# Quantized tiles of a feed-forward stage turned by DMA transposes instead of TensorE

**Profiler page.** One profiled execution on the slowest core, in us unless ns is written; L12 is line 12 of the kernel. 1 busy time (PEld: TensorE's weight loads), 2 busy tenths in 40 slices (PEclk: granted clock), 3 DMA queues, 4 the chain that ended last, 5 costly groups with the idle time before them and its releaser, 6 DMA issues. The chain is left out here.

```text
span 2225.3 us, 58497 instructions
## 1 busy us (share of the span) xinstructions
PE 2124.3 (95%) x21537; PEld 1485.9 (67%) x21560; DVE 1909.2 (86%) x4323; ACT 1372.9 (62%) x3891; POOL 1042.6 (47%) x1539
## 2 busy tenths in 40 slices
PE   5899999999999999999999999999999998868998
PEld 3576777777777777777777777777777765744544
DVE  8999988888889898989898989898999885467786
ACT  5566666666666667676776767766656554214665
POOL 2546454544445454545354545454535352125554
PEclk9999999999999999999999999999999999888999
DMA  5122333333333234433343443332232222140000
GB/s 140 51 70 75 85 84 82 85 85 86 85 81 85 71 84 95 95 87 95 90 95 92 94 94 95 94 76 67 61 68 52 58 52 55 28 168 6 22 22 29
DMA packets 455177, 169.17 MB, mean 76 GB/s; under 512 B 378310, under 2 KB 433894, under 8 KB 454380
## 3 DMA queue, kind: packets, MB, share of 16 engines
q1 hardware_dynamic: 454892, 165.43, 30.7%
HBM read 83.30 MB, written 56.90 MB: 63 GB/s over the span
## 5 line engine op out<-in xcount | busy, mean ns | idle before, releaser
L1494 DVE SCALAR_TENSOR_TENSOR d_y<-bank,d_cw,d_y 128x508 f32<-128x508 f32 (+2 forms) x576 | 421.8, 732 | 9.5 <-ACT d_y L1256 1.3
L853 POOL TENSOR_SCALAR d_ms<-d_sso 128x4 f32<-128x4 f32 x64 | 14.6, 228 | 524.9 <-ACT d_junk L1395 524.9
L800 POOL TENSOR_TENSOR d_Gm<-cst,gh 128x512 f16<-128x512 f32 x128 | 131.1, 1045 | 189.3 <-DVE d_ohl L1661 189.3
L1667 DVE SCALAR_TENSOR_TENSOR x<-bank,x 128x512 f32<-128x512 f32 x128 | 88.1, 689 | 139.6 <-PE bank L1067 139.6
L836 POOL TENSOR_TENSOR d_V<-d_tok,d_kinv 128x640 f32<-128x640 f32 (+1 forms) x128 | 109.7, 878 | 176.6 <-DVE d_prod L1583 170.1
L1263 ACT ACTIVATE d_th<-d_y 128x512 f32<-128x512 f32 x192 | 121.4, 632 | 113.6 <-DVE d_y L1500 88.9
L1256 ACT ACTIVATE d_y<-bank,d_cw 128x512 f32<-128x512 f32 x192 | 131.0, 683 | 66.1 <-PE bank L919 63.7
L883 POOL TENSOR_SCALAR d_K<-d_tok,d_Em 128x96 f32<-128x96 f32 x256 | 156.0, 624 | 0.1
L1305 ACT ACTIVATE d_tok<-bank 128x384 f32<-128x384 f32 x256 | 125.7, 491 | 39.4 <-PE bank L935 35.6
L1385 ACT ACTIVATE d_Dl<-bank 128x384 f32<-128x384 f32 x128 | 62.3, 491 | 123.5 <-PE bank L1043 123.5
L1380 ACT ACTIVATE d_thg<-bank 128x384 f32<-128x384 f32 x128 | 62.2, 486 | 119.7 <-PE bank L1031 119.7
(11 more groups left out here) (337 smaller groups left out, 6542.1 us busy)
## 6 DMA issues: line engine op xcount, KB each, us to landing
normed<-d_ohl SPq DMA_DIRECT2D x64, 384.0 KB, 3.7
lt_blocks<-d_LT SPq DMA_DIRECT2D x64, 256.0 KB, 2.9
d_fw<-turned_gate_w SPq DMA_DIRECT2D x32, 256.0 KB, 3.1
d_X<-x_blocks SPq DMA_DIRECT2D x128, 64.0 KB, 2.4
d_XT<-x_blocks SPq DMA_DIRECT2D x128, 64.0 KB, 2.4
d_fw<-turned_val_w SPq DMA_DIRECT2D x32, 256.0 KB, 3.2
d_fw<-turned_out_w SPq DMA_DIRECT2D x32, 256.0 KB, 2.7
d_st<-in_L_attn_Wg_dram SPq DMA_DIRECT2D x16, 384.0 KB, 4.0
```

The lines of the kernel that those rows point to most:

```text
L800: nc.gpsimd.tensor_tensor(Gm[:, w, :, :], over(U, 1, B), over(gh[:, w, n, :], 2, P), ALU.mult).then_inc(s["Gm_ready"], 1)
L1494: nc.vector.scalar_tensor_tensor(out=yy[:, :, tap:], in0=pp[:, :, 0:P - tap], scalar=cw[:, ds(st.kp, 1), t, 3 - tap], in1=yy[:, :, tap:], ...
L1667: nc.vector.scalar_tensor_tensor(out=xs, in0=bank[(6, 5, 7, 4)[i]][:, :], scalar=1.0 / (SO * SW), in1=xs, op0=ALU.mult, op1=ALU.add).then_ ...
```

**Starting point.**

| | before |
|---|---|
| median of three runs | 2225.74 us |
| the profiled execution's own time | 2227.09 us |
| its span in the trace | 2225.3 us |
| TensorE matmuls busy | 2124.3 us (95%) |
| VectorE busy | 1909.2 us (86%) |
| ScalarE busy | 1372.9 us (62%) |
| GpSimd busy | 1042.6 us (47%) |
| window 2140 to 2200 us: TensorE / VectorE / ScalarE / GpSimd busy | 59.63 / 47.43 / 39.25 / 35.80 us |
| the same window: granted TensorE clock, share of DMA | 1.00, 0.05 |

**Reference program.**

```python
def bit_linear(x, w, b):
    scale_x = 127.0 / jnp.clip(jnp.max(jnp.abs(x), axis=-1, keepdims=True), 1e-05, None)
    x_dq = jnp.clip(jnp.round(x * scale_x), -128.0, 127.0) / scale_x
    gamma_w = jnp.clip(jnp.mean(jnp.abs(w)), 1e-05, None)
    w_dq = jnp.clip(jnp.round(w / gamma_w), -1.0, 1.0) * gamma_w
    return jnp.einsum('bsd,hd->bsh', x_dq, w_dq) + b

x = x + ffn(layernorm(x))
# ffn: gate = silu(bit_linear(x, gate_w, gate_b)); val = bit_linear(x, val_w, val_b)
#      bit_linear(gate * val, out_w, out_b), hidden width 2048
```

**Patch.** The input of a tile and its scale parts now lie side by side in one SBUF tile (`hs`), and one DMA transpose from SBUF to SBUF turns both into `hsT`. Each half of the quantized activations is turned by a DMA transpose of its own, and `aq` has two buffers. SyncE's queue issues all of them, with the stores of the output, in a fixed order. TensorE and ScalarE still turn the input of the first tile and the activations of the last one. The input's transposition is issued in the same iteration as before; the waits are changed to the new semaphores.

```diff
+        hs = fb("hs", [P, D + P], BF16)
+        hq, s6 = hs[:, 0:D], hs[:, D:D + P]
+        hsT = [fb(f"hsT{p}", [P, KC + 1, P], BF16) for p in range(2)]
+        hqT = [tile[:, 0:KC, :] for tile in hsT]
+        s6T = [tile[:, KC, :] for tile in hsT]
-        aq = fb("aq", [P, FF], BF16)
+        aq = [fb(f"aq{p}", [P, FF], BF16) for p in range(2)]
...
+        def turned_in(t):
+            return 16 * t + 2 if t >= 0 else 0
...
-            for t in range(NT):
+            def turn_h(t):
+                sp.wait_ge(ffn["hq_ready"], t + 1)
+                sp.wait_ge(ffn["split_link"], 4 * t + 4)
+                past(sp, ffn["val_done"], (t - 1) * FB)
+                sp.dma_start_transpose(hsT[t % 2][:, :, :], hs[:, :]).then_inc(ffn["hT_ready"], 16)
+
+            def turn_a(t, h):
+                sp.wait_ge(ffn["aq_ready"], 2 * t + h + 1)
+                past(sp, ffn["out_done"], t)
+                sp.dma_start_transpose(aqT[:, h * 8:(h + 1) * 8, :], aq[t % 2][:, h * HF:(h + 1) * HF]).then_inc(ffn[f"aqT_in{h}"], 16)
+
+            def store(t):
                 sp.wait_ge(ffn["out_ready"], t + 1)
                 sp.dma_start(io["out"].rearrange("b t d -> (b t) d")[row[t] * P:(row[t] + 1) * P], outt[t % 2][:, :]).then_inc(stored[t % 2], 16)
+
+            for u in range(NT + 2):
+                if u + 1 < NT:
+                    turn_h(u + 1)
+                if 0 < u < NT:
+                    turn_a(u - 1, 0)
+                    turn_a(u - 1, 1)
+                if u > 1:
+                    store(u - 2)
...
@@ TensorE, output(t)
-                    if k % 8 == 0:
-                        pe.wait_ge(ffn["aqT_ready"], 2 * t + k // 8 + 1)
+                    if k % 8 == 0 and t < NT - 1:
+                        pe.wait_ge(ffn[f"aqT_in{k // 8}"], 16 * t + 16)
+                    elif k % 8 == 0:
+                        pe.wait_ge(ffn["aqT_ready"], k // 8 + 1)
...
@@ TensorE, loop over u
-                if u + 1 < NT:
-                    turn_h(u + 1)
-                if last:
+                    hidden(u, 3)
+                if u == NT:
                     turn_a(u - 1, 0)
-                if now:
-                    hidden(u, 3)
-                if last:
                     turn_a(u - 1, 1)
...
@@ ScalarE, loop over u
-                if nxt:
-                    turned_h(u + 1)
-                if last:
-                    turned_a(u - 1, 0)
                 if now:
                     silu(u, 3)
-                if last:
+                if u == NT:
+                    turned_a(u - 1, 0)
                     turned_a(u - 1, 1)
...
@@ VectorE, quantize(t) and, in the same way, GpSimd's split(t)
-                past(v, ffn["hT_done"], t)
+                past(v, ffn["hT_done"], min(t, 1))
+                past(v, ffn["hT_ready"], turned_in(t - 1))
...
@@ VectorE, quantize_a(t, h)
-                past(v, ffn["aqT_done"], 2 * t - 1 + h)
+                past(v, ffn[f"aqT_in{h}"], 16 * (t - 1))
```

More of the change, by code:

```diff
@@ L1826, in stage_sets_and_ffn @@
         hr = fb("hr", [P, D])
-        hq = fb("hq", [P, D], BF16)
-        hqT = [fb(f"hqT{p}", [P, KC, P], BF16) for p in range(2)]
+        hs = fb("hs", [P, D + P], BF16)
[3 more added lines that the diff above has]
+        s6T = [tile[:, KC, :] for tile in hsT]
         g4 = [fb(f"g4{p}", [P, 4]) for p in range(2)]
-        s6 = fb("s6", [P, P], BF16)
         s2 = fb("s2", [P, 2])
-        s6T = [fb(f"s6T{p}", [P, P], BF16) for p in range(2)]
         fs = [fb(f"fs{p}", [P, 2]) for p in range(3)]
@@ L1843, in stage_sets_and_ffn @@
         f_names = """frstd_ready norm_link hn_ready hr_ready hq_ready fs_ready split_link hT_done hT_ready gate_done val_done silu_ready zv_ready
-            prod_ready act_link scale_ready fo_ready round_ready aq_ready aqT_done aqT_ready xo_ready out_done out_ready""".split()
+            prod_ready act_link scale_ready fo_ready round_ready aq_ready aqT_done aqT_ready aqT_in0 aqT_in1 xo_ready out_done out_ready""".split()
         ffn = {name: fsem(name) for name in f_names}
@@ L1883, in _ @@
             nc.gpsimd.memset(grow[:, :], 0.0).then_inc(s["made"], 1)
-            nc.gpsimd.memset(s6[:, :], 0.0).then_inc(s["made"], 1)
+            nc.gpsimd.memset(s6, 0.0).then_inc(s["made"], 1)
             nc.gpsimd.tensor_copy(idb[:, :], ident).then_inc(s["made"], 1)
@@ L1908, in split @@
                 pool.wait_ge(ffn["hn_ready"], t + 1)
-                past(pool, ffn["hT_done"], t)
+                past(pool, ffn["hT_done"], min(t, 1))
+                past(pool, ffn["hT_ready"], turned_in(t - 1))
                 if t == 0:
@@ L1984, in turn_h @@
                 pe.wait_ge(ffn["split_link"], 4 * t + 4)
-                past(pe, ffn["hT_ready"], 2 * t)
                 turned = bank[7][:, :].bitcast(BF16)
@@ L1988, in turn_h @@
                     nc.tensor.transpose(turned[:, k * P:(k + 1) * P], hq[:, k * P:(k + 1) * P], idb[:, :])
-                nc.tensor.transpose(turned[:, D:D + P], s6[:, :], idb[:, :]).then_inc(ffn["hT_done"], 1)
+                nc.tensor.transpose(turned[:, D:D + P], s6, idb[:, :]).then_inc(ffn["hT_done"], 1)
             def hidden(t, f):
                 if f == 0:
-                    pe.wait_ge(ffn["hT_ready"], 2 * t + 2)
+                    pe.wait_ge(ffn["hT_ready"], turned_in(t))
                 fsl = slice(f * 512, (f + 1) * 512)
@@ L1999, in hidden @@
                     nc.tensor.matmul(bank[f % 2][:, :], hqT[t % 2][:, k, :], wgT[:, k, fsl], start=(k == 0), stop=False)
-                nc.tensor.matmul(bank[f % 2][:, :], s6T[t % 2][:, :], grow[:, fsl], start=False, stop=True).then_inc(ffn["gate_done"], 1)
+                nc.tensor.matmul(bank[f % 2][:, :], s6T[t % 2], grow[:, fsl], start=False, stop=True).then_inc(ffn["gate_done"], 1)
                 past(pe, ffn["zv_ready"], t * FB + f - 1)
@@ L2009, in turn_a @@
                 pe.wait_ge(ffn["aq_ready"], 2 * t + h + 1)
-                past(pe, ffn["aqT_ready"], 2 * t - 1 + h)
                 for k in range(8):
-                    last = nc.tensor.transpose(bank[(6, 4)[h]][:, :].bitcast(BF16)[:, k * P:(k + 1) * P], aq[:, (h * 8 + k) * P:(h * 8 + k + 1) * P], idb[:, :])
+                    last = nc.tensor.transpose(bank[(6, 4)[h]][:, :].bitcast(BF16)[:, k * P:(k + 1) * P], aq[t % 2][:, (h * 8 + k) * P:(h * 8 + k + 1) * P], idb[:, :])
                 last.then_inc(ffn["aqT_done"], 1)
@@ L2075, in turned_h @@
                 past(a, ffn["hT_done"], t + 1)
-                past(a, ffn["val_done"], (t - 1) * FB)
                 turned = bank[7][:, :].bitcast(BF16)
                 nc.scalar.activation(hqT[t % 2][:, :, :].rearrange("p k t -> p (k t)"), turned[:, 0:D], ACT.Copy).then_inc(ffn["hT_ready"], 1)
-                nc.scalar.activation(s6T[t % 2][:, :], turned[:, D:D + P], ACT.Copy).then_inc(ffn["hT_ready"], 1)
+                nc.scalar.activation(s6T[t % 2], turned[:, D:D + P], ACT.Copy).then_inc(ffn["hT_ready"], 1)
             def silu(t, f):
@@ L2094, in turned_a @@
             def turned_a(t, h):
-                a.wait_ge(ffn["aqT_done"], 2 * t + h + 1)
+                a.wait_ge(ffn["aqT_done"], h + 1)
                 past(a, ffn["out_done"], t)
@@ L2204, in quantize @@
                 v.wait_ge(ffn["hr_ready"], t + 1)
-                past(v, ffn["hT_done"], t)
-                nc.vector.tensor_scalar(hq[:, :], hr[:, :], ROUND, 127.0, ALU.subtract, ALU.min).then_inc(ffn["hq_ready"], 1)
+                past(v, ffn["hT_done"], min(t, 1))
+                past(v, ffn["hT_ready"], turned_in(t - 1))
+                nc.vector.tensor_scalar(hq, hr[:, :], ROUND, 127.0, ALU.subtract, ALU.min).then_inc(ffn["hq_ready"], 1)
             def value(t, f):
@@ L2239, in quantize_a @@
                 v.wait_ge(ffn["round_ready"], 2 * t + h + 1)
-                past(v, ffn["aqT_done"], 2 * t - 1 + h)
-                nc.vector.tensor_scalar(aq[:, hsl], zg[t % 2][:, hsl], ROUND, 127.0, ALU.subtract, ALU.min).then_inc(ffn["aq_ready"], 1)
+                past(v, ffn[f"aqT_in{h}"], 16 * (t - 1))
+                nc.vector.tensor_scalar(aq[t % 2][:, hsl], zg[t % 2][:, hsl], ROUND, 127.0, ALU.subtract, ALU.min).then_inc(ffn["aq_ready"], 1)
             def result(t):
```

**Predicted.** TensorE was taken to bound the feed-forward loop; 1.2 us of transposes less 0.2 us allowance, over 15 iterations, gave 15 us off, hence 2211 us predicted, range 2203 to 2234.

**Effect.** The kernel now needs 0.67% less time.

The changed kernel takes 2213.36 us (median of five runs, 2210.02 to 2214.72) against 2226.34 us for the kernel before (five runs beside it). The ratio is 0.9933, 95% interval 0.9922 to 0.9944; by the two medians, 13 us less.

What follows compares the result with a forecast made beforehand.

Steps and rivals of the forecast that it cites:

- 15 x (1.2 - 0.2) = 15 us: Feed-forward loop: 15 iterations each save 1.2 us of TensorE transposes, less 0.2 us per tile allowed for losses.
- TensorE is the limit, and its transposes are the gain: Feed-forward loop: of 12.39 us per iteration, 52 matmuls need 11.2 us; the other 1.2 us are 21 transposes.
- ScalarE's copies are not on the path: Feed-forward loop: the ScalarE copies that go, and the last tile's that stay, were claimed off the path; no gain counted.
- DMA latency fits, but narrowly: Replacement transposes: 3 to 4 us against 5.4 us for the input, 4 to 4.5 against 5.7 for the activations' second half.
- both of its terms: Transpose latency of 3 to 4 us (five blocks) or 4 to 4.5 (eight); late store taking 1 to 2 us from 5.4.
- The output store comes late behind the activations' transpose: SyncE's queue: the store stands behind the second activation transpose and may land 1 to 2 us later, delaying GpSimd's residual add.
- The 0.2 us per tile held back as a loss: Feed-forward loop: allowance of 0.2 us per tile for the later store and VectorE's smaller slack.
- the 18 us that 15 iterations could give: Feed-forward loop: taking the transposes off TensorE in 15 iterations saves at most 18 us.

**Why the prediction was right.**

The prediction was 2211 us; 2213.36 was measured. By the two traces, the feed-forward stage itself gave 15.05 us, where 15 x (1.2 - 0.2) = 15 us were forecast.

- **TensorE is the limit, and its transposes are the gain: right, and the main cause.** Before, an iteration took 12.39 us, of which 52 matmuls of 512 columns at 0.215 us apart are 11.2 us and 21 transposes at 0.056 us are the rest. After, it takes 11.26 us. With 21 dummy transposes put back on TensorE, while DMA transposes still deliver the data and ScalarE stays relieved, it takes 12.40 us, and the kernel 2226.76 us, 0.9998 of before. With only the input turned by DMA, 5 of the 21 are gone and the period is 12.11 us; with only the activations turned by DMA, 16 are gone and it is 11.50 us. Both follow 0.056 us for each transpose.

- **ScalarE's copies are not on the path: right before the change, not quite after it.** With TensorE's transposes in place, relieving ScalarE gave nothing (12.40 us). With them gone, copies put back on ScalarE made the period 11.51 instead of 11.26 us. The chain there: VectorE computes the activation scale, ScalarE rounds the first half and then applies SiLU to the second gate step, and the fourth step's gate weights wait for that bank. The changed kernel's loads already wait 0.36 us for this SiLU.

- **DMA latency fits, but narrowly: right; both of its terms were off, in opposite directions.** Three to 4 us were estimated for five blocks and 4 to 4.5 for eight; they landed in 2.6 and 3.0 us. The estimate came from twelve-block transposes out of DRAM, median 4.6 us. Against that, the store was to cost 1 to 2 us of the time for the input, and at worst it cost 2.7. Between the landing of the input and the first load of its gate weights 0.05 to 3.2 us were left, median 2.1. In the tightest iteration 2.6 us just sufficed, where the estimated 3 to 4 us would have made TensorE wait; that the errors cancel there is luck. One more transpose ahead of it in the queue, 1.25 us of delay, left the time as it was (2212.29 us) but made TensorE's loads wait 1.07 us in one of 15 iterations; four made them wait up to 4.0 us and the kernel took 2253.87 us. The Trainium skill, "DMA: Bandwidth & Descriptors", section "Anatomy of one DMA — SWDGE (gpsimd) path", has a fixed cost of about 2 us for a DMA, most of it completion. It is stated for another issuing path; the rows here, 2.6 us for five blocks and 3.0 us for eight, agree with a large fixed part and a small one by size.

- **The output store comes late behind the activations' transpose: it does, but not by standing in the queue, and it has a price.** The store is issued 0.03 us after VectorE has written the tile, before and after. It lands later: 2.0 us after its issue in nearly all iterations before, 2.0 to 4.4 us after. Where the store is issued a good microsecond further behind the activations' second transpose, as with the dummy transposes on TensorE (period 12.40 us), all 16 stores landed in 2.0 to 2.2 us. So the transpose still in flight is the likely cause; why only some stores suffer isn't shown, and two late ones, 3.3 us in the kernel before and 3.5 us with only the input turned by DMA, had no transpose of activations near. GpSimd's wait for the store was 1.36 to 1.39 us in most iterations before and 1.32 to 3.82 after. The input's scale parts, which GpSimd makes behind it, were complete 1.9 us after the start of the output product before, and 2.4 to 4.7 us after.

- **The 0.2 us per tile held back as a loss: the right size, and in part for the reason given.** Of the 18 us that 15 iterations could give, 3 were lost. A normal iteration loses 0.06 us (11.26 against 11.20), and some are longer, up to 11.56 us; between the first and the 14th output product the loss is 13 x 1.2 - 14.1 = 1.5 us. Two of the three longest come from the late store by a way that the forecast didn't have: GpSimd's residual add slides onto VectorE's conversion of the input and holds it up.

```profile
2166.22 1.27 POOL L1954 TENSOR_TENSOR f_outt<-x,ob 128x512 f32<-128x512 f32 x1 [2.15 <-DMA out_dram<-f_outt]
...
2167.04 0.73 DVE L2225 TENSOR_SCALAR f_hs<-f_hr 128x512 bf16<-128x512 f32 x1
...
2171.34 0.55 PEld L2024 LDWEIGHTS bank<-wgT,f_hsT 128*128 128x128 bf16 x4 [0.66 <-ACT f_zg L2108]
```

The conversion took 0.73 instead of 0.42 us, the activation scale, the rounding and the SiLU behind it came as much later, and the period was 11.56 instead of 11.25 us. In the next iteration it took 0.64, and the period was 11.47. When only the input or only the activations were turned by DMA, or the input's transpose was issued twice, one such conversion took 1.47 to 1.50 us and that period grew by 0.8 to 1.1 us. At the start, one group of four gate matmuls took 1.87 us instead of 1.07: in this execution the granted clock was still 0.50 there, its lower level of 1.2 GHz, and in the kernel before it was already up at the same group. This lies ahead of the first transpose that was taken out. No loss came from a wait of TensorE for a DMA: the changed kernel's trace has none in this stage.

- **The 2 us between 2211 and 2213.36** are no more than the spread of the runs of one kernel, 2210.02 to 2214.72 us. In the two traces 0.95 us of it lies in stages that the change doesn't touch.

The rule that speaks against such a change: the Trainium skill, "VectorE: DVE Perf Modes", section "Rules for kernel authors", sends a 128x128 transpose to TensorE where PSUM will do as a destination, and the page's table of transpose paths gives 390 ns on TensorE and 1309 ns by DMA. This trace has 219 ns for one transpose on TensorE and 56 ns from one to the next. By time per transpose TensorE is far ahead of the DMA's 2.6 us for five. The DMA wins here because TensorE was the limit and the transfers landed in time; the DMA's share of the window had been 0.06.

**What to carry to other kernels.**

Price work that is taken off a saturated engine by the distance from one instruction to the next on it (here 0.056 us for each transpose, not the 219 ns that the profile gives one), and check the replacement by its landing against the moment its data is needed, in the schedule that will hold afterwards, and in its tightest iteration, not in a typical one. A dummy of the removed work put back on each engine by itself tells in one run which engine's time was the gain. Look as well at the other transfers that will be in flight with the new ones. Here some stores landed up to 2.4 us later. The input's transpose, which comes behind them, was still in time, once by next to nothing. But GpSimd's addition, which waits for the store, then fell on a conversion of VectorE, and that did cost time.

**What was not expected of the hardware.**

- Landing grew little with size: 2.6 us for five blocks and 3.0 us for eight, SBUF to SBUF, with 42% of the DMA engines' time in use in the window; the queue was held 1.20 us and 1.23 us.
- A late GpSimd addition holds up a VectorE conversion to bf16. VectorE's 128x512 conversion, otherwise 0.42 us, took 1.43 us in the kernel with four scratch transposes ahead of each input transpose, beginning 0.11 us after a GpSimd addition of 1.26 us, and 1.47, 1.48 and 1.50 us in three others, beginning 0.05 to 0.08 us after one. Where it began 0.8 us or more after the start of the addition it took 0.73 and 0.64 us. All of these end 0.28 or 0.29 us after the addition does. Some of the 128x1024 conversions (f_aq) last 0.90 instead of 0.69 us, where they overlap a GpSimd product. The Trainium skill, "SBUF — State Buffer", section "Terms", has VectorE and GpSimd arbitrate for one pair of ports, with the loser blocked for the other's whole instruction. These rows agree with that; no run here isolates it.

```profile
2113.03 1.26 POOL L1957 TENSOR_TENSOR f_outt<-x,ob 128x512 f32<-128x512 f32 x1 [4.81 <-DMA out_dram<-f_outt]
...
2113.14 1.43 DVE L2228 TENSOR_SCALAR f_hs<-f_hr 128x512 bf16<-128x512 f32 x1
```
